# Head of a selective-scan stage: the order of its projections, one bank for the gates, and the place of two B and C products

**Trace summary.** The page is one execution under the profiler, slowest core; times in us unless marked ns, Lnnn a source line. Parts: engine busy times, 40 slices in busy tenths (PEclk is TensorE's granted clock), DMA queues, the critical chain, the costliest instruction groups (busy, mean ns, idle before and its releaser), DMA issues.

```text
span 191.8 us, 3692 instructions; the slowest of 8 cores (191.2 to 191.8 us)
## 1 busy us (share of the span) xinstructions
PE 175.7 (92%) x1315; PEld 154.8 (81%) x1315; DVE 151.2 (79%) x348; ACT 118.8 (62%) x257; POOL 65.4 (34%) x73
## 2 busy tenths in 40 slices
PE   7799999977879899999999799899999899999994
PEld 7588666557878799968846788899999698999993
DVE  1768579276868867987897999999999777999932
ACT  2464787993647635550478889997860069867330
POOL 4370356582210200003110299899996110000000
PEclk9999999999999999999999999999999999999999
DMA  5999999994000000000000500000444992000000
GB/s 149 245 322 331 330 319 333 341 334 182 2 0 3 0 0 0 3 0 0 2 0 5 181 38 2 3 2 0 100 149 125 309 289 102 0 3 0 0 0 27
DMA packets 5089, 20.31 MB, mean 106 GB/s; under 512 B 960, under 2 KB 1616, under 8 KB 3408
## 3 DMA queue, kind: packets, MB, share of 16 engines
q1 hardware_dynamic: 5072, 20.08, 33.0%
HBM read 19.94 MB, written 0.14 MB: 105 GB/s over the span
## 4 chain that ended last, share of the span: by engine, by line
PE 57%; DVE 23%; ACT 9%; issue 5%; POOL 3%; DMA 2%; DVEq 0%; POOLq 0%; ACTq 0%
PE m_y L1388 6%; PE m_u L1373 5%; ACT m_decay L1520 3%; DVE m_conv L1592 3%; PE a_m L438 2%; PE a_scoresT L426 2%; PE e_out L1759 2%; DVE s_won L1069 2%; DMA X<-in_x 2%; PE e_turned L1800 2%; PE e_out L1761 2%; PE e_out L1760 2%; PE s_gate_up L1016 2%; PE e_gate L1760 2%; PE e_gate L1761 2%
## 5 line engine op out<-in xcount | busy, mean ns | idle before, releaser
L1643 DVE TENSOR_TENSOR_SCAN m_h<-m_decay,m_u 128x256 f32<-128x256 f32 x64 | 37.7, 662 | 0.8 <-ACT m_decay L1520 0.5
L1520 ACT ACTIVATE m_decay<-m_deltaT,m_A 128x256 f32<-128x256 f32 x64 | 26.9, 498 | 1.5 <-DVE m_h L1643 1.4
L221 DVE TENSOR_TENSOR experts_low<-experts,experts_high 128x768 fp32r<-128x768 f32 (+1 forms) x26 | 22.7, 900 | 0.0
L214 ACT ACTIVATE experts_high<-experts 128x768 fp32r<-128x768 f32 (+1 forms) x30 | 22.0, 795 | 0.0
L1373 PE MATMUL m_u<-m_b_diag,m_dxT 128*128 128x256 f32 x128 | 19.7, 296 | 1.5 <-ACT m_deltaT L1547 0.8
L1281 POOL TENSOR_TENSOR m_h<-m_h,m_C 128x512 f32<-128x512 f32 x15 | 19.0, 1285 | 2.5 <-DVE m_h L1643 2.5
L1373 PEld LDWEIGHTS m_u<-m_b_diag,m_dxT 128*128 128x128 f32 x128 | 16.5, 190 | 2.4 <-ACT m_deltaT L1547 1.1
L1388 PE MATMUL m_y<-m_h,identity 128*128 128x128 f32 x128 | 16.5, 275 | 0.0
L1388 PEld LDWEIGHTS m_y<-m_h,identity 128*128 128x128 f32 x128 | 15.6, 192 | 0.1
L1907 DVE SCALAR_TENSOR_TENSOR e_act<-e_up,e_share,e_silu 128x96 f32<-128x96 f32 (+2 forms) x34 | 8.9, 318 | 4.1 <-ACT e_silu L1844 2.3
L622 ACT ACTIVATE a_probsT<-a_scoresT 128x512 f32<-128x512 f32 x16 | 8.7, 595 | 3.4 <-PE a_scoresT L426 3.3
(11 more groups left out here) (392 smaller groups left out, 501.8 us busy)
## 6 DMA issues: line engine op xcount, KB each, us to landing
experts<-in_experts SPq DMA_DIRECT2D x9, 1152.0 KB, 15.4
f_gate<-in_f_gate SPq DMA_DIRECT2D x1, 1024.0 KB, 10.2
f_up<-in_f_up SPq DMA_DIRECT2D x1, 1024.0 KB, 12.8
f_down<-in_f_down SPq DMA_DIRECT2D x1, 1024.0 KB, 14.8
m_C<-c_scratch SPq DMA_DIRECT2D x1, 1024.0 KB, 5.8
wq<-in_wq SPq DMA_DIRECT2D x2, 256.0 KB, 4.6
wk<-in_wk SPq DMA_DIRECT2D x2, 256.0 KB, 5.1
m_in<-in_m_in SPq DMA_DIRECT2D x1, 512.0 KB, 15.1
```

The lines of the kernel that those rows point to most:

```text
L214: eng.activation(high[:, at], whole[:, at], ACT.Copy).then_inc(self.high_r, 1)
L221: eng.tensor_tensor(low[:, at], whole[:, at], high[:, at].bitcast(F32), ALU.subtract).then_inc({"dve": self.low_dve_r, "pool": self.low_po ...
L1520: op = eng.activation(dec[:, k % ND, n, :], delta[:, e, :], ACT.Exp, scale=A[:, at:at + 1])
L1643: op = eng.tensor_tensor_scan(hb[k % NB][:, n, :], dec[:, k % ND, n, :], ins[:, n, :], 0.0, ALU.mult, ALU.add)
```

**Old kernel.**

| | before |
|---|---|
| median of 3 runs | 194.14 us (193.66 to 194.2) |
| the profiled execution | 193.61 us |
| its span, slowest core | 191.8 us |
| spans of all cores | 191.2 to 191.8 us |
| granted TensorE clock | 1.000 (core 6: 0.998) |
| busy, share of the span | PE 92%, PEld 81%, DVE 79%, ACT 62%, POOL 34% |
| chain that ended last | PE 57%, DVE 23%, ACT 9%, issue 5%, POOL 3%, DMA 2% |

**Computes.**

```python
x = resid * rsqrt(mean(resid * resid, -1) + eps) * norm_w
skip = x @ W_skip.T                       # the gates, 512 channels
x = x @ W_in.T                            # the input projection, 512 channels
x = silu(causal_conv1d(x, conv_w, 4 taps) + conv_b)
delta = softplus(x @ W_d1.T @ W_d2.T + b_d2)   # rank 128 between the two
Bt, Ct = x @ W_Bm.T, x @ W_Cm.T           # 16 columns each
h = exp(delta * A) * h + (delta * x) * Bt      # scan over 256 positions
y = einsum(h, Ct) + x * W_D
return resid + (y * silu(skip)) @ W_out.T
```

**Patch.** The four input projections are issued one after the other, each with its own signal, and the sixteen gate matmuls follow them, into the bank `TR`, with one signal. The fourth projection reuses the first bank as soon as the first tap of that tile is made. ScalarE applies Silu to all four gates in one instruction, between the Silus of the second and the third tile. The Silu of the first tile is issued after the third tile's eviction, that of the second after the fourth's. The B and C product of the third tile is issued behind the last product of delta. The transposes of B, which write to `TR`, wait for the gates' Silu.

```diff
--- before.py
+++ after.py
@@ -1207,6 +1207,7 @@
         xnT1_r, z_act, mv5_r = sem("xnT1_r"), sem("z_kept_r"), sem("mean_var5_r")
         padded, in_ps, cin_r, pad_r, gt_r, first_r, tap_r, cv_r, x2_r = (
             sem(n) for n in ("padded", "in_ps", "conv_in_r", "carried_r", "gate_r", "first_tap_r", "tap_r", "conv_r", "x2_r"))
+        gate_ps = sem("gate_ps")
         d1_ps, d1_r, d2_ps, z_r, az_r, ez_r, lz_r, dl_r, dx_r = (
             sem(n) for n in ("d1_ps", "d1_r", "d2_ps", "z_r", "abs_r", "exp_r", "ln_r", "delta_r", "dx_r"))
         bc_r = nm.bc_kept
@@ -1307,25 +1308,37 @@
             for e in range(KE):
                 cols = slice(e * P, (e + 1) * P)
                 if e >= 3:
-                    eng.wait_ge(cin_r, e - 1)
-                    eng.wait_ge(gt_r, e - 2)
+                    eng.wait_ge(first_r, e - 2)
                 for k in range(KD):
                     if e == 0 and k == 1:
                         eng.wait_ge(xnT1_r, 1)
-                    eng.matmul(IN[e % 3][:, 0:S], w["m_in"][0][:, k, cols], nm.xnT[:, k, :], start=(k == 0), stop=(k == KD - 1))
+                    mm = eng.matmul(IN[e % 3][:, 0:S], w["m_in"][0][:, k, cols], nm.xnT[:, k, :], start=(k == 0), stop=(k == KD - 1))
+                mm.then_inc(in_ps, 1)
+            for e in range(KE):
                 for k in range(KD):
-                    mm = eng.matmul(IN[e % 3][:, S:S + P], w["m_skip"][0][:, k, cols], nm.xnT[:, k, OWN_T],
+                    mm = eng.matmul(TR[:, e * P:(e + 1) * P], w["m_skip"][0][:, k, e * P:(e + 1) * P], nm.xnT[:, k, OWN_T],
                                     start=(k == 0), stop=(k == KD - 1))
-                mm.then_inc(in_ps, 1)
+            mm.then_inc(gate_ps, 1)
             for name in ("m_d1", "m_bc", "m_d2"):
                 eng.wait_ge(w[name][1], 16)
-            for e in range(KE):
-                eng.wait_ge(x2_r, e + 1)
-                d1_mm = eng.matmul(D1, w["m_d1"][0][:, e, :], x2[:, e, :], start=(e == 0), stop=(e == KE - 1))
-                if e == KE - 1:
-                    d1_mm.then_inc(d1_ps, 1)
-                bc_mm = eng.matmul(BC[0:2 * NS, 0:S], w["m_bc"][0][:, e, :], x2[:, e, :], start=(e == 0), stop=(e == KE - 1))
-            bc_mm.then_inc(bc_ps, 1)
+
+            def to_delta(i):
+                e = i
+                eng.wait_ge(x2_r, i + 1)
+                return eng.matmul(D1, w["m_d1"][0][:, e, :], x2[:, e, :], start=(i == 0), stop=(i == KE - 1))
+
+            def to_bc(i):
+                e = i
+                return eng.matmul(BC[0:2 * NS, 0:S], w["m_bc"][0][:, e, :], x2[:, e, :], start=(i == 0), stop=(i == KE - 1))
+
+            to_delta(0)
+            to_bc(0)
+            to_delta(1)
+            to_bc(1)
+            to_delta(2)
+            to_delta(3).then_inc(d1_ps, 1)
+            to_bc(2)
+            to_bc(3).then_inc(bc_ps, 1)
 
             def z(e):
                 eng.matmul(Z[e], w["m_d2"][0][:, e * P:(e + 1) * P], d1[:, :], start=True, stop=True).then_inc(d2_ps, 1)
@@ -1413,6 +1426,7 @@
             z(0)
             z(1)
             eng.wait_ge(b2_r, 1)
+            eng.wait_ge(gt_r, 1)
             for k in range(NBLK):
                 mm = eng.transpose(TR[:, k * NS:(k + 1) * NS], b_twice[:, k, :, :].rearrange("p g t -> p (g t)"),
                                    nm.ident[0:NS, 0:NS])
@@ -1480,10 +1494,13 @@
                 if e:
                     eng.activation(cin[:, e, :, KC - 1:], rows, ACT.Copy).then_inc(cin_r, 1)
                 eng.activation(cv[:, e, :, :], rows, ACT.Copy, scale=small.conv_w[:, e * KC + KC - 1:(e + 1) * KC]).then_inc(first_r, 1)
-                eng.activation(gate[:, e, :], IN[e % 3][:, S:S + P], ACT.Silu).then_inc(gt_r, 1)
-                if e:
-                    convolved(e - 1)
-            convolved(KE - 1)
+                if e == 2:
+                    convolved(0)
+            convolved(1)
+            eng.wait_ge(gate_ps, 1)
+            eng.activation(gate[:, :, :], TR[:, :].rearrange("p (e t) -> p e t", e=KE), ACT.Silu).then_inc(gt_r, 1)
+            convolved(2)
+            convolved(3)
             eng.preload_act_table_set("natural_log_exp_and_others")
 
             def logs(e):
```

**Forecast.** The prediction took the head of the scan's stage as a serial chain: -0.46 us at the eviction and +0.53 us for the late product, +0.07 us on 194.14. It forecast no measurable change, 194.15 us, likely 193.6 to 194.6.

**Outcome.** The kernel needs nearly the same time, 0.17% more.

The changed kernel takes 194.17 us (median of 20 runs) against 193.87 us for the kernel before, measured beside it in as many. The ratio is 1.0017, with a 95% interval from 1.001 to 1.0024: about 0.3 us slower, small but clear of the noise. The time lies in the forecast range of 193.6 to 194.6 us. That no change would be measurable did not hold in the strict sense: +0.07 us was forecast, +0.3 us came.

A forecast was written before the change was run, and what follows sets the result against it.

The forecast's parts named there:

- The cost of the late product: Behind delta's last product: a second B and C product exposes some 0.53 us of TensorE and delays the B values as much.
- The gain of the head: Head of the scan's stage: the first eviction no longer waits for four gate products, moving the taps forward by about 0.46 us.
- the twelve taps follow at once: After the first eviction on VectorE: the twelve convolution taps start at once and run 5.88 us back to back.
- The 0.70 us before the taps: VectorE's idle time before the taps, free from 93.62 us: taken as room to begin them earlier; 193.45 us in the fast case.
- The single gate activation: On ScalarE: four gate activations become one wider one that fits between two Silus; no term in the sum.
- what one half earns, the other spends: Whole change: -0.46 us at the head and +0.53 us at the late product sum to +0.07 us; later work starts unchanged.
- the rival that the prediction gave 0.10: Slower kernel, chance 0.10: the moved B and C product costs its full 0.62 us while the early start is lost.

**Why the prediction was right in its outcome and wrong in its first half.**

The main cause of the measured 0.3 us is the B and C product of the third tile. It was moved behind delta's last product, where TensorE has no time to spare. Put back alone, the kernel takes 193.77 us, ratio 0.9998 (0.9989 to 1.0007) to the kernel before; moved alone in the kernel before, it gives 194.31 us, ratio 1.0025 (1.0015 to 1.0034). The changed kernel takes 194.17 us, ratio 1.0017 (1.001 to 1.0024).

- **The cost of the late product was right in kind and mis-sized.** The forecast was that the B and C product of the last tile already covers delta's eviction, so a second one stands bare, for some 0.53 us. It does stand bare: delta's second product starts at 102.40 us and not at 102.02 us, though the product ahead starts at the same time. But the chain of waits shows 0.98 us for two of them and 0.55 us for one, so the second costs 0.43 us, and the start moved by 0.38 us. Four matmul records of these short products in a row take 1.05 us, less than twice the 0.62 us of two.
- **The gain of the head was wrong.** The forecast was that the first eviction, freed from four gate products, carries VectorE's convolution taps forward by 0.46 us. The eviction moved (by 0.45 us against the first projection), and the taps did not: they start 2.91 us after the first projection in both kernels. The step that failed is "the twelve taps follow at once". They also need the carry column of the first tile, a step of three columns on GpSimd, which has no term in the forecast. It took 0.32 us in the kernel before and 0.77 us in the new one, and so ended no sooner. The table counts in us from the start of the first projection; "changed head" is the changed kernel with the B and C product put back, and "one subtraction less" means that GpSimd makes one of VectorE's two subtractions ahead of the taps, at a later time:

| kernel | VectorE's other work ends | carry column | ScalarE's first tap | taps start | after the last of the two |
|---|---|---|---|---|---|
| before | 2.21 | 2.39 | 2.43 | 2.91 | 0.48 |
| changed | 2.21 | 2.40 | 1.98 | 2.91 | 0.51 |
| changed head, carry by ScalarE | 2.21 | 1.80 | 2.15 | 2.62 | 0.47 |
| changed head, PSUM copy for a subtraction | 2.20 | 1.95 | 1.98 | 2.46 | 0.48 |
| changed head, one subtraction less | 1.33 | 1.95 | 1.97 | 2.09 | 0.12 |
| before, one subtraction less | 1.34 | 2.39 | 2.43 | 2.54 | 0.11 |

- **The gain was there, behind the carry.** In the changed head with a copy from PSUM of the same length in the place of VectorE's second subtraction, the carry took 0.32 us again, the taps started 0.45 us earlier, and the kernel took 193.44 us (ratio 0.9981). That is the forecast's 0.46 us. With the carry made by ScalarE the last signal came 0.25 us earlier, the taps 0.29 us, and the kernel took 193.63 us (ratio 0.9985). What holds the carry up is the subtraction that runs beside it. The Trainium skill, "SBUF — State Buffer", section "Who interferes with whom", says that a VectorE instruction with two SBUF inputs contends with a GpSimd instruction that reads SBUF, and that one with at most one SBUF input (outside the two-port modes) does not. The traces agree: 0.77 us beside the subtraction of two SBUF operands, 0.32 us beside the copy from PSUM.
- **The 0.70 us before the taps were not room for an earlier start alone.** The forecast read VectorE's idle time that way. In the first four rows of the table 0.47 to 0.51 us pass after the last signal; with one subtraction less ahead of the taps it is 0.11 to 0.12 us, in the new head (193.19 us, ratio 0.997) and in the old kernel (193.37 us, ratio 0.9984). This second gain, some 0.37 us at the taps, has nothing to do with the change, and why the time is longer while VectorE works until shortly before is open.
- **The single gate activation was rightly left out of the sum.** One of 0.58 us replaces four of 0.28 to 0.29 us, between two Silus that wait for VectorE anyway. The head alone, with it, measures no difference.
- **The two errors, and luck.** Expected were -0.46 and +0.53 us; the runs show about 0 and +0.38 us. The sum stayed small, so the outcome held, but "what one half earns, the other spends" is not what happened: nothing was earned. In its mechanism the result is nearer to the rival that the prediction gave 0.10, an early start that is lost and a product that costs in full, with 0.38 us in place of its 0.62. That the forecast time of 194.15 us came so near to 194.17 us is luck: the larger set of runs put the kernel before at 193.87 us and not at 194.14.

**What to carry to other kernels.**

Before a signal is moved forward, list every signal that its waiter needs, with its end. Here a second one came 0.04 us ahead of the first, so moving one could gain nothing unless the other moved too. Then look at what the moved work will run beside: started 0.4 us earlier, a step of 0.32 us on GpSimd fell under a subtraction on VectorE, took 0.77 us, and gave the whole gain back. Filler put behind the last input of a critical product is free only up to the length of the eviction that it covers; one such product covered it, and the second came out of the idle time that it had been filling for nothing.

**What the runs showed of the hardware that was not expected.**

- VectorE does not always take up waiting work equally soon. From the last signal to the taps 0.47 to 0.51 us passed when it had been at work until at most 0.22 us before that signal, or beyond it, behind a subtraction and behind a copy from PSUM alike; and 0.11 to 0.12 us when it had been idle for 0.64 us or more. The work ahead and the idle time are not the whole story: elsewhere in the kernel before, a VectorE instruction behind a subtraction of the same kind, which ended 0.18 us before the last signal (a product, until 53.66 us), started 0.11 us after that signal. Nothing here tells why. These are its rows:

```profile
52.49 0.99 DVE L221 TENSOR_TENSOR experts_low<-experts,experts_high 128x768 fp32r<-128x768 f32 x1
...
53.06 0.60 PE L776 MATMUL q_gu<-q_turned 128*128 128x256 bf16 x4 [0.33 <-ACT q_turned L831]
...
53.77 0.48 DVE L902 SCALAR_TENSOR_TENSOR q_gate<-q_gu,q_scale,q_x_scale_row 128x256 f32<-128x256 f32 x1 [0.30 <-PE q_gu L776]
```

- A GpSimd operation on 3 columns takes 0.30 to 0.32 us alone and 0.77 us when it begins under a VectorE subtraction that still has 0.58 us to go (93.07 to 93.65); it is recorded as ending 0.19 us after the subtraction. It takes 0.54 to 0.58 us when it begins within 0.05 us after a VectorE tap, which has two SBUF operands too. Begun with only 0.14 us of the subtraction to go, in the kernel before, it took 0.32 us.
- Where the chain of waits has the taps following ScalarE's tap with 0.43 us of "issue" between them, as in the kernel before, removing other work shortened that "issue" to 0.06 us. These are the two chains, of before and of the kernel before with one subtraction less (DVEq is VectorE's queue, which takes up the signal):

```profile
93.47 0.37 ACT m_conv L1482
...
93.84 0.05 DVEq L1589
93.89 0.43 issue
94.32 0.49 DVE m_conv L1592
```

```profile
93.45 0.37 ACT m_conv L1484
93.82 0.05 DVEq L1591
93.87 0.06 issue
93.93 0.50 DVE m_conv L1594
```
